# Banks of an attention in two groups: three for score blocks, two neighbouring pairs for maximum blocks

## The chip, the cores and the metric

The kernel runs on one core of a Trainium2 chip. Its time is the device time in microseconds. TensorE (PE, with its weight loads as PEld) multiplies into PSUM, which has eight banks of 512 float32 values per partition. ScalarE (ACT) and VectorE (DVE) read the banks; GpSimd (POOL) works beside them on SBUF, and SyncE (SP) issues most transfers. Each engine runs its own instructions in order, and they wait for each other by semaphores.

## The reference

One transformer layer on x of shape 2 x 2048 x 256: attention with 16 heads of 16 channels and rotary positions, its output projection, a residual and a layer norm; then a mixture of 12 experts (three chosen per token, softmax of their gate logits, GELU between an up and a down product), a residual and a second layer norm. The attention is the part that matters here:

```python
scores = jnp.einsum('bhqd,bhkd->bhqk', q, k) / np.sqrt(HD).astype(np.float32)
attn = jax.nn.softmax(scores, axis=-1)
out = jnp.einsum('bhqk,bhkd->bhqd', attn, v)
...
x = _layernorm(x + _L0_attn_ref(x, ...), axis=-1)
x = _layernorm(x + _L0_ffn_ref(x, ...), axis=-1)
```

## The kernel before

The program has a front (projections, rotation), the attention, an output and routing stage, and the experts. Only the attention is changed.

The attention works on pairs of heads, and for each pair on two halves of the 2048 queries: 32 halves in all. A half is 16 steps, one for each block of 128 keys; there are 512 steps. It is written as a list of events, which TensorE, ScalarE and VectorE each walk through for their own part:

- **ST** (`scores`, L768): one block of 128 keys against 512 queries, 50 rows deep. The two additional rows hold the negated maxima of the queries, so that ScalarE can take the exponential straight from the bank into `probs` (L1017). A step has four: ST0 and ST1 of the first head, ST2 and ST3 of the second.
- **S** (`max_scores`, L746): one block of 128 queries against 512 keys, for the maxima of a later half. Two of them (c = 0 and c = 1) form one pair, of which VectorE takes the maximum along the 1024 keys into `mpart` (`largest_of`, L1142). A step has two pairs; below they are called a0, a1 and b0, b1. When the 32 pairs of a half are through, `largest` (L1124, L1126, L1128) puts the maxima together in three small VectorE instructions.
- **M** (`max_rows`, L755): once in a half, in its step 12, TensorE transposes those maxima into a bank. ScalarE copies them out (`row_of_maxima`, L976), and SP takes them by way of DRAM into the rows that ST of the next half reads.
- **PV** (`pv`, L784): in two parts per step, the product of `probs` and the values of two steps ago, accumulated in `pv_bank`. After each half ScalarE stores that bank (`stored`, L1002), for which the next half's first PV waits.

ST and S of one moment lie in different halves of TensorE's rows (rows 0 to 49 and rows 64 up, or the other way round). Half a step on TensorE, called a half-step below, is ST, S, ST, S, PV.

PSUM's seven ring banks are shared. Every ST, S and M takes a turn in the list's order, and turn n has bank `BANKS[n % 7]` with `BANKS = (0, 4, 1, 5, 2, 6, 3)`. Before it writes, TensorE waits for the reader of turn n - 7 (`free_bank`, L719): since ST and S alternate, an ST waits as a rule for VectorE's reduction of an S, and an S waits for ScalarE's exponential of an ST. M shifts this by one for the seven turns behind it. In one pair out of seven the two banks are not neighbours, and `largest_of` takes them in two instructions (L1145, L1146). `pv_bank` is the eighth bank.

In step 12 of a half the order is ST0, a0, ST1, a1, M, PV part 0, ST2, b0, ST3, b1, PV part 1. The last 22 steps of the attention have no S.

Of the kernel before, what the change touches and what calls it, by code (L numbers as in the profile page):

```python
# [8 lines left out]
X = mybir.AxisListType.X  # L9

P = 128
B, S, D = 2, 2048, 256
# [20 lines left out]
ST = 256  # L33
# [15 lines left out]
def program(nc, x, x_t, w_qk, w_v, w_o, b_qk, b_v, b_o, rope, w_gate, w_exp, b_exp, out):  # L49
    def sb(name, shape, dt=f32):  # L50
        return nc.alloc_sbuf_tensor(name, shape, dt)

    def sem(name):
        return nc.alloc_semaphore(name)
# [23 lines left out]
    mpart = sb("mpart", [P, 2, HPP, QH // P, S // QC])  # L78
# [5 lines left out]
    second = sb("second", [P, 2, 2, QC])  # L84
# [5 lines left out]
    def carve(region, *shape):  # L90
        n = int(np.prod(shape))
        view = region[:, at[0]:at[0] + n]
        at[0] += n
        names = "abcde"[:len(shape)]
        if len(shape) == 1:
            return view
        return view.rearrange(f"p ({' '.join(names)}) -> p {' '.join(names)}",
                              **{k: s for k, s in zip(names, shape)})
# [27 lines left out]
    count = carve(free, E)  # L126
# [7 lines left out]
    first = carve(free, E)  # L134
# [33 lines left out]
    ring = nc.alloc_psum_tensor("ring", [P, 7, QC], f32)  # L168
    banks = [ring[:, i, :] for i in range(7)] + [nc.alloc_psum_tensor("pv_bank", [P, QC], f32)[:, :]]
# [14 lines left out]
    s_aread, s_wread = sem("bank_read_by_scalar"), sem("banks_read_by_vector")  # L184
# [14 lines left out]
    S_LEAD, M_LAG, PV_LAG = 12, 5, 2  # L199
# [30 lines left out]
    def maxima(n):  # L230

        out = [("S", n, c) for c in range(SW // QC)] if n < N_S else []
        done = n - M_LAG
        if done >= 0 and done % PER_HALF == PER_HALF - 1 and done < N_S:
            out.append(("M", done // PER_HALF))
        return out

    N_FRONT = PER_HALF + S_LEAD
# [21 lines left out]
    def of_step(g):  # L260

        first, second = [maxima(N_FRONT + 2 * g + k) for k in range(2)]
        cut = [[x for x in m if x[0] == "S"] for m in (first, second)]
        yield ("ST", g, 0)
        yield from cut[0][0:1]
        yield ("ST", g, 1)
        yield from cut[0][1:2]
        yield from [x for x in first + second if x[0] == "M"]
        if g >= PV_LAG:
            yield ("PV", g - PV_LAG, 0)  # L270
        yield ("ST", g, 2)
        yield from cut[1][0:1]
        yield ("ST", g, 3)
        yield from cut[1][1:2]
        if g >= PV_LAG:
            yield ("PV", g - PV_LAG, 1)

    def closing():
        for g in range(N_STEP - PV_LAG, N_STEP):
# [3 lines left out]
    def attention():  # L283
        for g in range(N_STEP):
            yield from of_step(g)
        yield from closing()


    turns, a_turn, reader = {}, {("M", 0): 0}, []
    for event in attention():  # L290
        if event[0] in ("ST", "M"):
            a_turn[event] = len(a_turn)
            reader.append(("scalar", a_turn[event] + 1))
        elif event[0] == "S":
            reader.append(("vector", event[1] + 1))
        else:
            continue
        turns[event] = len(turns)

    BANKS = (0, 4, 1, 5, 2, 6, 3)  # L300

    def bank_of(event):
        if event[0] == "M" and event[1] == 0:
            return 7
        if event[0] == "S" and event[1] < N_FRONT:
            return 3 + 2 * (event[1] % 2) + event[2]
        return BANKS[turns[event] % 7]

    def s_place(n):

        half, i = divmod(n, PER_HALF)
        return half, i // 4, i // 2 % 2, 1 - i % 2
# [23 lines left out]
    with block as blk:  # L336
# [351 lines left out]
        def _(pe):  # L688
# [29 lines left out]

            def free_bank(event):  # L719

                n = turns.get(event)
                if event[0] == "S" and event[1] < N_FRONT:
                    if event[2] == 0 and event[1] >= 2:
                        pe.wait_ge(s_wread, event[1] - 1)
                elif n is None:
                    pass
                elif n < 7:

                    if bank_of(event) >= 3:
                        pe.wait_ge(s_wread, N_FRONT - 1 + (bank_of(event) >= 5))  # L730
                else:
                    who, count = reader[n - 7]
                    pe.wait_ge(s_aread if who == "scalar" else s_wread, count)
                return banks[bank_of(event)]

            def max_scores(event):
                _, n, c = event
                half, t, kh, h = s_place(n)
                p, qh = divmod(half, 2)
                if n % (2 * PER_HALF) == 0 and c == 0:  # L740

                    pe.wait_ge(s_kq[p % 2], 16 * 12 * (p // 2 + 1 + (NCB - 1) * (p % 2 == 0)))
                dst = free_bank(event)
                rows = slice(RW * h, RW * h + ROWS)
                q_at, k_at = QH * qh + P * t, SW * kh + QC * c
                last = nc.tensor.matmul(dst, kq[rows, p % 2, 0, q_at:q_at + P],  # L746
                                        kq[rows, p % 2, 1, k_at:k_at + QC], start=True, stop=True)
                if c == SW // QC - 1:
                    last.then_inc(s_wfull, 1)

            def max_rows(event):
                _, half = event
                pe.wait_ge(s_nm, half + 1)
                dst = free_bank(event)
                nc.tensor.transpose(dst[0:32, 0:P], nm[:, half % 2].rearrange("p h l t -> p (h l t)"), identf[:, :]).then_inc(s_afull, 1)  # L755

            def scores(event):
                _, g, i = event
                half, kt = divmod(g, TPB)
                p, qh = divmod(half, 2)  # L760
                h, c = divmod(i, 2)
                if kt == 0 and i == 0:

                    pe.wait_ge(s_m, 32 * (half + 1))
                dst = free_bank(event)
                rows = slice(RW * h, RW * h + ROWS + 2)
                q_at = QH * qh + QC * c
                nc.tensor.matmul(dst, kq[rows, p % 2, 1, kt * P:(kt + 1) * P],  # L768
                                 kq[rows, p % 2, 0, q_at:q_at + QC], start=True, stop=True).then_inc(s_afull, 1)
# [19 lines left out]
            for event in front_events():  # L789
# [5 lines left out]
                elif event[0] == "V":  # L795
                    _, c, o = event
# [5 lines left out]
                else:  # L802
                    kind, c, o = event
# [281 lines left out]
        def _(dve):  # L1085
# [34 lines left out]
            def largest(half):  # L1120

                slot = half % 2
                dve.wait_ge(s_wread, PER_HALF * (half + 1))
                nc.vector.tensor_reduce(nmax[:, slot], mpart[:, slot], X, ALU.max, negate=True).then_inc(s_nmstep, 1)  # L1124
                dve.wait_ge(s_nmstep, 2 * half + 1)
                nc.vector.tensor_copy(nm[:, slot, :, 0, :].bitcast(f32r), nmax[:, slot]).then_inc(s_nmstep, 1)  # L1126
                dve.wait_ge(s_nmstep, 2 * half + 2)
                nc.vector.tensor_tensor(nm[:, slot, :, 1, :], nmax[:, slot], nm[:, slot, :, 0, :], ALU.subtract).then_inc(s_nm, 1)  # L1128
# [6 lines left out]
            def largest_of(event):  # L1135
                n = event[1]
                half, t, kh, h = s_place(n)
                low, high = sorted(bank_of(("S", n, c)) for c in range(2))
                two = mpart[:, half % 2, h, t, 2 * kh:2 * kh + 2]
                dve.wait_ge(s_wfull, n + 1)  # L1140
                if high == low + 1:
                    nc.vector.tensor_reduce(two, ring[:, low:high + 1, :], X, ALU.max).then_inc(s_wread, 1)  # L1142
                else:

                    nc.vector.tensor_reduce(two[:, 0:1], banks[low], X, ALU.max)  # L1145
                    nc.vector.tensor_reduce(two[:, 1:2], banks[high], X, ALU.max).then_inc(s_wread, 1)  # L1146
                if n % PER_HALF == PER_HALF - 1:
                    largest(half)

            for event in front_events():  # L1150
                if event[0] == "A":
                    _, c, o = event
                    rotate_first(c, o)
                elif event[0] == "S" and event[2] == 1:
                    largest_of(event)

            pieces = {N_FRONT + 2 * (TPB * (piece_half(k) + 2) + 1): k for k in range(6)}
            for event in attention():
                if event[0] == "S" and event[2] == 1:
                    largest_of(event)  # L1160
                    if event[1] in pieces:
                        inverse(pieces[event[1]])
# [302 lines left out]
```

## Time and profile before

| | us |
|---|---|
| median of 3 runs | 2402.59 |
| lowest and highest of them | 2398.0, 2406.66 |
| profiled execution | 2408.94 |
| its span, first to last instruction | 2407.0 |
| granted TensorE clock, mean of the span | 0.945 |

The profiled execution is its own run; times of instructions come from it alone. The attention with its S blocks lies between about 146 and 1411 us of the span, and its steps without S end at about 1468 us. Engines overlap, so busy times are read stretch by stretch. TensorE's matmuls are pipelined: the start of a weight load, from one half-step's first load to the next, shows its pace better than the matmuls' ends, which are modelled.

### The profile page before, as it was taken

What the parts mean: (1) busy time and instruction counts of PE and PEld (TensorE: products, weight loads), DVE (VectorE), ACT (ScalarE), POOL (GpSimd) and SP (SyncE); (2) the same over time, 40 slices, a digit from 0 to 9 for tenths busy, and PEclk for the clock granted to TensorE, in tenths of its full rate; (3) what the DMA queues carried; (4) which work ended last, traced back from release to release, by engine and by line L of the source; (5) the groups of instructions that cost most, each with busy time, mean ns of one, the idle gap of its engine ahead of it and who ended that gap; (6) DMA issues with size and microseconds to landing.
All of it is one profiled execution on the core that took longest, in us unless ns stands there. A gap on an engine that the chain in (4) does not pass through costs nothing.

```text
span 2407.0 us, 51819 instructions
## 1 busy us (share of the span) xinstructions
PE 2209.1 (92%) x18812; PEld 1322.0 (55%) x18812; DVE 2059.6 (86%) x3258; ACT 1765.1 (73%) x3403; POOL 447.8 (19%) x316
## 2 busy tenths in 40 slices
PE   7999999999999999999999996735999999999992
PEld 3433333333333333333333334625999999999992
DVE  4679999999999999999999942655889898989885
ACT  2248888888888888888878884214888888888881
POOL 7540000000000000000220000672222222222222
PEclk9979999999999999999999997657999999999996
DMA  7340222022202240221122000345555554545335
GB/s 236 103 115 5 33 31 33 5 47 35 33 4 33 40 107 10 32 32 23 34 31 33 5 12 22 138 150 166 134 126 163 148 125 125 143 125 160 73 52 155
DMA packets 111904, 185.16 MB, mean 77 GB/s; under 512 B 26048, under 2 KB 84928, under 8 KB 102720
## 3 DMA queue, kind: packets, MB, share of 16 engines
q1 hardware_dynamic: 89376, 153.73, 25.0%
q0 software_dynamic: 21600, 28.46, 6.3%
q8 instruction: 107, 1.75, 0.3%
q10 hardware_dynamic: 768, 0.79, 0.1%
q14 instruction: 53, 0.43, 0.1%
HBM read 193.68 MB, written 58.43 MB: 105 GB/s over the span
## 4 chain that ended last, share of the span: by engine, by line
PE 53%; DVE 35%; POOL 5%; issue 3%; ACT 2%; DMA 1%; SPq 0%; ACTq 0%; POOLq 0%; DVEq 0%
DVE mpart L1142 27%; PE ring L911 14%; PE ring L768 11%; PE pv_bank L784 10%; PE ring L892 7%; PE pv_bank L892 7%; POOL slots L665 3%; DVE mpart L1145 3%; DVE mpart L1146 2%; PE ring L877 1%; PE ring L698 1%; PE ring L746 1%; ACT part L1002 1%; ACT probs L1017 1%; PE ring L693 0%
## 5 line engine op out<-in xcount | busy, mean ns | idle before, releaser
L1017 ACT ACTIVATE probs<-ring 128x512 f32<-128x512 f32 x2048 | 1112.4, 595 | 190.9 <-PE ring L768 68.4
L1142 DVE TENSOR_REDUCE mpart<-ring 128x2 f32<-128x1024 f32 x883 | 1071.3, 1223 | 48.7 <-PE ring L746 45.0
L768 PE MATMUL ring<-kq 50*128 50x512 f32 x2048 | 756.6, 449 | 12.3 <-DVE mpart L1142 8.7
L746 PE MATMUL ring<-kq 48*128 48x512 f32 x2048 | 750.2, 451 | 5.9 <-DVE mpart L1142 5.7
L784 PE MATMUL pv_bank<-probs,v_all 128*32 128x256 f32 x8192 | 662.3, 396 | 6.1 <-ACT part L1002 6.1
L768 PEld LDWEIGHTS ring<-kq 50*128 50x128 f32 x2048 | 306.4, 187 | 444.2 <-DVE mpart L1142 301.3
L911 PE MATMUL ring<-x_r,w_r 128*128 128x256 f32 x2832 | 396.2, 287 | 6.1 <-DVE w_r L1299 4.6
L784 PEld LDWEIGHTS pv_bank<-probs,v_all 128*32 128x32 f32 x8192 | 162.4, 108 | 374.7 <-issue 201.2
L911 PEld LDWEIGHTS ring<-x_r,w_r 128*128 128x128 f32 x2832 | 364.2, 194 | 6.6 <-issue 4.7
L1061 ACT ACTIVATE arena<-ring,bup_sb 128x256 f32<-128x256 f32 x472 | 242.7, 514 | 129.8 <-PE ring L911 127.6
L746 PEld LDWEIGHTS ring<-kq 48*128 48x128 f32 x2048 | 305.0, 187 | 25.7 <-DVE mpart L1142 21.2
L676 POOL DMA_INDIRECT acc<-arena,dest x118 | 190.5, 1615 | 539.2 <-DVE arena L1347 503.3
L892 PE MATMUL ring<-w_r,h_r 128*128 128x256 f32 x1416 | 246.8, 283 | 1.1 <-DVE arena L1347 1.1
L892 PE MATMUL pv_bank<-w_r,h_r 128*128 128x256 f32 x1416 | 246.8, 283 | 0.0
L1062 ACT ACTIVATE h_r<-ring,bup_sb 128x256 fp32r<-128x256 f32 x472 | 245.8, 521 | 0.0
L892 PEld LDWEIGHTS ring<-w_r,h_r 128*128 128x128 f32 x1416 | 203.7, 192 | 1.3 <-DVE arena L1347 1.3
L892 PEld LDWEIGHTS pv_bank<-w_r,h_r 128*128 128x128 f32 x1416 | 203.8, 192 | 0.0
L648 POOL TENSOR_TENSOR attn<-attn,den 128x1024 f32<-128x1024 f32 x6 | 14.3, 2384 | 1007.0 <-DMA den<-inverses 1007.0
L1355 DVE TENSOR_TENSOR h_r<-arena,h_r 128x256 fp32r<-128x256 f32 x472 | 188.5, 421 | 12.9 <-ACT h_r L1062 11.7
L1299 DVE TENSOR_TENSOR w_r<-v_all,w_r 128x1024 fp32r<-128x1024 f32 x118 | 144.1, 1222 | 48.9 <-ACT w_r L1041 48.9
L1305 DVE TENSOR_TENSOR w_r<-v_all,w_r 128x1024 fp32r<-128x1024 f32 x118 | 144.2, 1222 | 30.6 <-ACT w_r L1046 30.6
L1041 ACT ACTIVATE w_r<-v_all 128x1024 fp32r<-128x1024 f32 x118 | 130.0, 1102 | 34.2 <-DMA v_all<-w_exp 34.2
(144 smaller groups left out, 1493.2 us busy)
## 6 DMA issues: line engine op xcount, KB each, us to landing
v_all<-w_exp SPq DMA_DIRECT2D x118, 1024.0 KB
kq<-turned SPq DMA_DIRECT2D x180, 128.0 KB, 6.0
turned<-stage SPq DMA_DIRECT2D x32, 512.0 KB, 3.9
arena<-slots SPq DMA_DIRECT2D x59, 264.0 KB, 3.1
bdn_sb<-b_exp SPq DMA_DIRECT2D x59, 128.0 KB, 2.1
arena<-x_t SPq DMA_DIRECT2D x8, 512.0 KB, 5.9
attn<-part SPq DMA_DIRECT2D x128, 32.0 KB
den<-inverses SPq DMA_DIRECT2D x64, 64.0 KB, 2.3
```

The costliest lines, as they stand in the source:

```text
L676: nc.gpsimd.indirect_dma_start(out=acc, out_offset=bass.IndirectOffsetOnAxis(ap=dest[:, slot, t:t + 1], axis=0), in_=y_sb[:, slot, t, :], ...
L746: last = nc.tensor.matmul(dst, kq[rows, p % 2, 0, q_at:q_at + P], kq[rows, p % 2, 1, k_at:k_at + QC], start=True, stop=True)
L768: nc.tensor.matmul(dst, kq[rows, p % 2, 1, kt * P:(kt + 1) * P], kq[rows, p % 2, 0, q_at:q_at + QC], start=True, stop=True).then_inc(s_afu ...
L784: last = nc.tensor.matmul(banks[7][32 * i:32 * i + VW, cols], v_all[:, p, kt, i // 2, :], probs[:, g % 4, i, cols], start=(kt == 0 and par ...
L892: last = nc.tensor.matmul(banks[6 + t][:, 0:D], h_r[:, slot, a, hc, t * P:(t + 1) * P], w_r[:, slot, b, WUP + hc * D:WUP + (hc + 1) * D], ...
L911: last = nc.tensor.matmul(banks[2 + hc % 4][:, 0:ST], w_r[:, slot, a, c * H + hc * P:c * H + (hc + 1) * P], x_r[:, slot, b, c], start=(c = ...
L1017: nc.scalar.activation(probs[:, g % 4, i, :], bank, ACT.Exp, scale=float(1.0 / np.sqrt(HD))).then_inc(s_aread, 1)
L1061: nc.scalar.activation(h_raw[:, hc], banks[2 + hc % 4][:, 0:ST], ACT.Gelu, bias=bup)
L1062: nc.scalar.activation(h_r[:, slot, 0, hc], banks[2 + hc % 4][:, 0:ST], ACT.Gelu, bias=bup).then_inc(s_gelu, 1)
L1142: nc.vector.tensor_reduce(two, ring[:, low:high + 1, :], X, ALU.max).then_inc(s_wread, 1)
L1305: nc.vector.tensor_tensor(w_r[:, slot, 1, part], w_raw[:, slot, part], w_r[:, slot, 0, part].bitcast(f32), ALU.subtract).then_inc(s_dnlo, 1)
L1355: nc.vector.tensor_tensor(h_r[:, slot, 1, hc], h_raw[:, hc], h_r[:, slot, 0, hc].bitcast(f32), ALU.subtract).then_inc(s_hlo, 1)
```

## The change

The turns over seven banks are replaced by two groups. Banks 0, 1 and 2 go round among ST and M: turn n of these (M of half 0 is turn 0 and keeps bank 7) has bank (n - 1) % 3 and waits for ScalarE to have read turn n - 3. Banks 3 to 6 are two neighbouring pairs: pair n of S has banks 3, 4 or 5, 6 by its parity, as in the front, and its first block waits for VectorE's reduction of pair n - 2; its second block waits for nothing. Each reduction is therefore one instruction over two neighbouring banks, and the two-instruction form (L1145, L1146) is gone. The list of events is written shorter; its order is the same but for one thing: M stands behind the step's first PV part and no longer ahead of it.

```diff
@@ of_step @@
-        cut = [[x for x in m if x[0] == "S"] for m in (first, second)]
-        yield ("ST", g, 0)
-        yield from cut[0][0:1]
-        yield ("ST", g, 1)
-        yield from cut[0][1:2]
-        yield from [x for x in first + second if x[0] == "M"]
-        if g >= PV_LAG:
-            yield ("PV", g - PV_LAG, 0)
-        yield ("ST", g, 2)
-        yield from cut[1][0:1]
-        yield ("ST", g, 3)
-        yield from cut[1][1:2]
-        if g >= PV_LAG:
-            yield ("PV", g - PV_LAG, 1)
+        beside = [x for x in first + second if x[0] == "S"]
+        for i in range(4):
+            yield ("ST", g, i)
+            yield from beside[i:i + 1]
+            if i % 2 and g >= PV_LAG:
+                yield ("PV", g - PV_LAG, i // 2)
+            if i == 1:
+                yield from [x for x in first + second if x[0] == "M"]
@@ banks @@
-    turns, a_turn, reader = {}, {("M", 0): 0}, []
+    a_turn = {("M", 0): 0}
     for event in attention():
         if event[0] in ("ST", "M"):
             a_turn[event] = len(a_turn)
-            reader.append(("scalar", a_turn[event] + 1))
-        elif event[0] == "S":
-            reader.append(("vector", event[1] + 1))
-        else:
-            continue
-        turns[event] = len(turns)
-
-    BANKS = (0, 4, 1, 5, 2, 6, 3)
 
     def bank_of(event):
-        if event[0] == "M" and event[1] == 0:
-            return 7
-        if event[0] == "S" and event[1] < N_FRONT:
+
+        if event[0] == "S":
             return 3 + 2 * (event[1] % 2) + event[2]
-        return BANKS[turns[event] % 7]
+        turn = a_turn[event]
+        return (turn - 1) % 3 if turn else 7
@@ free_bank @@
-                n = turns.get(event)
-                if event[0] == "S" and event[1] < N_FRONT:
+                if event[0] == "S":
                     if event[2] == 0 and event[1] >= 2:
                         pe.wait_ge(s_wread, event[1] - 1)
-                elif n is None:
-                    pass
-                elif n < 7:
-
-                    if bank_of(event) >= 3:
-                        pe.wait_ge(s_wread, N_FRONT - 1 + (bank_of(event) >= 5))
-                else:
-                    who, count = reader[n - 7]
-                    pe.wait_ge(s_aread if who == "scalar" else s_wread, count)
+                elif a_turn[event] >= 4:
+                    pe.wait_ge(s_aread, a_turn[event] - 2)
                 return banks[bank_of(event)]
@@ largest_of @@
-                low, high = sorted(bank_of(("S", n, c)) for c in range(2))
-                two = mpart[:, half % 2, h, t, 2 * kh:2 * kh + 2]
+                at_bank = bank_of(("S", n, 0))
                 dve.wait_ge(s_wfull, n + 1)
-                if high == low + 1:
-                    nc.vector.tensor_reduce(two, ring[:, low:high + 1, :], X, ALU.max).then_inc(s_wread, 1)
-                else:
-
-                    nc.vector.tensor_reduce(two[:, 0:1], banks[low], X, ALU.max)
-                    nc.vector.tensor_reduce(two[:, 1:2], banks[high], X, ALU.max).then_inc(s_wread, 1)
+                nc.vector.tensor_reduce(mpart[:, half % 2, h, t, 2 * kh:2 * kh + 2], ring[:, at_bank:at_bank + 2, :], X,
+                                        ALU.max).then_inc(s_wread, 1)
```

## Rows read from the trace of the kernel before

**Rows 1.** The page's chain that ended last: by engine, by line.

```profile
PE 53%; DVE 35%; POOL 5%; issue 3%; ACT 2%; DMA 1%; SPq 0%; ACTq 0%; POOLq 0%; DVEq 0%
DVE mpart L1142 27%; PE ring L911 14%; PE ring L768 11%; PE pv_bank L784 10%; PE ring L892 7%; PE pv_bank L892 7%; POOL slots L665 3%; DVE mpart L1145 3%; DVE mpart L1146 2%; PE ring L877 1%; PE ring L698 1%; PE ring L746 1%; ACT part L1002 1%; ACT probs L1017 1%; PE ring L693 0%
```

**Rows 2.** Stretches: length, busy (instructions) of PE, PEld, DVE, ACT, POOL; PEclk, DMA.

```profile
300.00:1195.00 895.00, 878.54 (x8498) 327.07 (x8494) 872.38 (x879) 777.73 (x1456) 27.67 (x11) 1.00 0.20 34
1200.00:1216.00 16.00, 10.89 (x83) 3.69 (x77) 13.72 (x11) 7.25 (x15) 16.00 (x4) 0.68 0.00 0
```

**Rows 3.** The chain in order of time, 300 to 341 us: start, length, what.

```profile
306.96 0.69 DVE mpart L1145
307.66 0.60 DVE mpart L1146
...
310.09 4.54 DVE mpart L1142 x4
```

**Rows 4.** Timeline of weight loads, an ordinary half-step and the next one's first load.

```profile
306.16 0.18 PEld L768 LDWEIGHTS ring<-kq 50*128 50x128 f32 x1 [0.41 <-DVE mpart L1142]
...
306.27 0.19 PEld L768 LDWEIGHTS ring<-kq 50*128 50x128 f32 x1
...
307.39 0.18 PEld L768 LDWEIGHTS ring<-kq 50*128 50x128 f32 x1 [0.41 <-DVE mpart L1142]
```

**Rows 5.** Timeline of ScalarE: that half-step's two exponentials, and a `stored`.

```profile
306.69 0.60 ACT L1017 ACTIVATE probs<-ring 128x512 f32<-128x512 f32 x1
307.19 0.59 ACT L1017 ACTIVATE probs<-ring 128x512 f32<-128x512 f32 x1
...
329.39 0.60 ACT L1002 ACTIVATE part<-pv_bank 128x512 f32<-128x512 f32 x1
```

**Rows 6.** Timeline of weight loads: behind `largest` (twice) and behind `stored`.

```profile
311.28 0.18 PEld L768 LDWEIGHTS ring<-kq 50*128 50x128 f32 x1 [0.61 <-DVE mpart L1142]
...
330.04 0.16 PEld L784 LDWEIGHTS pv_bank<-probs,v_all 128*32 128x32 f32 x8 [0.63 <-ACT part L1002]
...
351.79 0.18 PEld L768 LDWEIGHTS ring<-kq 50*128 50x128 f32 x1 [0.67 <-DVE mpart L1142]
```

**Rows 7.** Line L1145 in the attention: count, ns (least, median, most), first and last start.

```profile
L1145 DVE TENSOR_REDUCE mpart<-ring x141: 628/692/694, 149.2 to 1408.5; 128x1 f32<-128x512 f32 x141
```

**Rows 8.** Timeline of weight loads around two M, of halves early and late.

```profile
313.74 0.18 PEld L768 LDWEIGHTS ring<-kq 50*128 50x128 f32 x1 [0.41 <-DVE mpart L1142]
...
314.74 0.09 PEld L755 LDWEIGHTS ring<-identf,nm 128*32 128x32 f32 x1 [0.69 <-issue]
...
315.53 0.18 PEld L768 LDWEIGHTS ring<-kq 50*128 50x128 f32 x1 [0.41 <-ACT mrow L976]
...
315.82 0.18 PEld L746 LDWEIGHTS ring<-kq 48*128 48x128 f32 x1
...
316.81 0.18 PEld L768 LDWEIGHTS ring<-kq 50*128 50x128 f32 x1 [0.41 <-ACT probs L1017]
...
1375.98 0.18 PEld L768 LDWEIGHTS ring<-kq 50*128 50x128 f32 x1 [0.41 <-DVE mpart L1142]
...
1379.10 0.18 PEld L768 LDWEIGHTS ring<-kq 50*128 50x128 f32 x1 [0.41 <-ACT probs L1017]
```

**Rows 9.** Timeline of weight loads around the last M, in steps without S.

```profile
1416.26 0.29 PEld L768 LDWEIGHTS ring<-kq 50*128 50x128 f32 x2 [0.41 <-ACT probs L1017]
...
1417.71 0.29 PEld L768 LDWEIGHTS ring<-kq 50*128 50x128 f32 x2 [0.41 <-ACT probs L1017]
...
1418.94 0.29 PEld L768 LDWEIGHTS ring<-kq 50*128 50x128 f32 x2 [0.41 <-ACT probs L1017]
```

**Rows 10.** Timelines of GpSimd, VectorE and weight loads at GpSimd's four adds of the output bias.

```profile
1198.78 18.08 POOL L657 TENSOR_TENSOR v_all<-v_all,bo_sb 128x2048 f32<-128x2048 f32 x4
...
1203.46 4.43 DVE L1128 TENSOR_TENSOR nm<-nmax,nm 128x16 f32<-128x16 f32 x1
...
1209.08 0.28 PEld L768 LDWEIGHTS ring<-kq 50*128 50x128 f32 x1 [5.59 <-DVE mpart L1142]
```

## The prediction

> **What bounds the kernel now.** The page's chain comes first, and it misleads here: it gives VectorE's reductions 27% of the span and their two-instruction form 5% [rows 1], as if VectorE set the attention's pace. The stretches come next: from 300 to 1195 us TensorE is busy for 878.5 of 895 us, VectorE for 872.4 and ScalarE for 777.7, at a granted clock of 1.00 [rows 2]. Two engines are near full, so only the spacing of instructions decides. Where VectorE has a backlog, four reductions go through in 4.54 us [rows 3], 1.135 us each; in an ordinary half-step the first weight loads lie 307.39 - 306.16 = 1.23 us apart [rows 4], and one reduction belongs to each half-step. VectorE could be quicker by 0.095 us per half-step, and TensorE is what holds it. Nor does TensorE's 1.23 us come from a wait for VectorE: in the last steps, which have no S at all, the first loads are still 1418.94 - 1417.71 = 1.23 us apart [rows 9]. So TensorE's own work sets the pace, and a saving has to come from a place where its first loads are more than 1.23 us apart.
>
> The reader should see three such places in every half of about 40.5 us. Behind `largest` the loads are idle for 0.61 or 0.67 us where 0.41 is usual [rows 4, 6]: 0.20 or 0.26 us are lost, since VectorE is late by its three small instructions. At the half's first PV the wait for `stored` ends late [rows 6]. And around M two half-steps take 316.81 - 313.74 = 3.07 us, late in the attention 1379.10 - 1375.98 = 3.12 us [rows 8], where two ordinary ones take 2.46.
>
> **M's wait goes.** M's turn lies seven behind that of b0 of the step before, so it waits for the reduction that is only just running. It is seen: the four reductions end at 310.09 + 4.54 = 314.63, and M's load comes at 314.74 [rows 3, 8], 1.00 us into its half-step, while ordinary work would have gone on at 0.66. After the change M waits for the exponential of ST3 of the step before, which has long ended, and `largest` ended some five half-steps earlier. M's own price, with nothing to wait for, is seen once: at the last M, without S, the half-step takes 1417.71 - 1416.26 = 1.45 us [rows 9], 0.22 more than 1.23. From the first to the last of the rows on M there are 28 regular passages (232.74 to 1375.98 us); worked out as in [rows 8], the two half-steps take 3.07 to 3.14 us, 3.10 in the mean, so 0.64 over 2.46. At 0.22 each, 28 x (0.64 - 0.22) = 12.0 us go, and 0.4 us for the first M at 192 us, which is of the same kind. The M at 1214 us lies in a stretch of slow clock, and the last one waits for nothing: 0 for both.
>
> Part of the 0.64 is the half-step behind M. There b1 lies seven turns behind a0 of the same step, as M took a turn; its load comes at 315.82, 0.18 us after its neighbour's place (315.53 + 0.11), and the half-step takes 1.28 [rows 8]. In the new order b1 waits for nothing, and b0 for a pair two back.
>
> M's price in its new place, behind PV, is shown by no row. Its lower bound is 0 (all of it under PV), its upper bound 0.44, twice the 0.22 of rows 9 (once on the way out of PV, once on the way into ST). I take 0.22, the nearest row. The Trainium skill, TensorEngine Tiling (Array Packing), Tiling Modes, Key Properties, says that a change of the tiling mode drains the array; M's full-height block lies between two other modes in either place, so by that rule the 0.22 stays and the sum with it, and without it the sum could grow by 29 x 0.22 = 6.4 us. In the trace the 0.22 agrees with the rule, for the old place only.
>
> M issues one copy on ScalarE and, through SP, three transfers of the maxima. They start about 1.23 - 1.00 = 0.23 us later in their half-step. Behind them is time: ST of the next half needs them seven half-steps later, 8.6 us, and no half-step there is over 1.23 today, so 0.23 us more cost nothing.
>
> **Three banks for ScalarE.** The question is whether ST now waits. Each ST needs the exponential three turns back; for ST1 that is the one of the half-step before's ST0. It ends at 306.69 + 0.60 = 307.29 [rows 5]; a release reaches TensorE in 0.05 us (`stored` ends at 329.99, its PV loads at 330.04 [rows 5, 6]), so at 307.34; and ST1's load is due 0.11 us into the next half-step [rows 4], at 307.50. There are 0.16 us to spare. The old order has the same condition: a1, seven turns behind the same ST0, loads beside ST1 and isn't late. So I take 0; a gain is excluded, as nothing waits there today, and what a later release would cost stands under the rivals.
>
> M takes a turn of the three, so ST3 of its step needs ST1's exponential: it ends at 307.78 in [rows 5], 1.62 us into the half-step, 1.67 with the release, and ST3 is due at 1.23 + 0.22 + 0.11 = 1.56. It is 0.11 us late; b1's lateness of 0.18 cost 0.05 [rows 8], so 0 to 0.05 per half, up to 1.5 us. I take 0.
>
> **Two pairs for VectorE.** Before, ST0 and ST2 wait for the reduction two pairs back; now a0 and b0 do, issued beside them in the same moment. For VectorE's lateness behind `largest` nothing changes: if ST0 goes ahead alone, a0 and with it a1 behind it are as late as before, and the half-step ends with a1. Lower bound: all 0.20 us in 28 halves, 5.6 us. I take 0.
>
> **No two-instruction reductions.** There are 141 [rows 7]. They take 0.69 + 0.60 = 1.29 us [rows 3], 0.06 over a half-step, and what hides this is VectorE's 0.095 to spare in the next one. Where the cover is thin, it shows: seven of the 28 losses behind `largest` are 0.26 and not 0.20 [rows 6]. Without splits I take 0.20 for all: 7 x 0.06 = 0.4 us. If VectorE did set the pace, it would be 141 x 0.06 = 8.5 us.
>
> **The sum.** 12.0 + 0.4 + 0.4 = 12.8 us. The profiled execution is 2408.94 us (span 2407.0), and would be 2396.1. It lies 6.4 us above the median of the runs shown, 2402.59; with the same 12.8 us the median becomes 2389.8, my forecast 2390. What follows the attention waits for its last PV, so it all moves forward.
>
> **The rivals.**
> - *The gain is given back at M.* M costs 0.44 in its new place, and ST3's wait is paid at 0.11 in full. For: no row has M behind PV. Against: the 0.22 of [rows 9], and the 0.18 that cost 0.05. Gain 28 x (0.64 - 0.55) = 2.5 us: 2400.
> - *VectorE sets the pace after all*, as the chain has it. Then M's wait was time in which VectorE worked on anyway, and only the splits go: 8.5 us, 2394. Against: 1.135 us each with a backlog.
> - *GpSimd's adds.* At 1203 us a `largest` instruction is stuck for 4.43 us while GpSimd adds the bias in four instructions of some 4.5 us [rows 10], and TensorE idles 5.6 us. If `largest` came so late, against GpSimd, that it met one more of these, 4.5 us are added: 2394. Against: both follow the same steps, and the shift is below 0.1 us.
> - *Slower: three banks are too few.* If the release of ST1 comes later than I read it, every half-step waits. The attention has some 1020 half-steps, so 0.013 us in each undoes the gain; 0.05 us would give 2390 + 51 = 2441. For: the group loses half a bank's depth. Against: the same condition is met by a1 today. Nor does the clock fall for small pauses: it is 1.00 (2.4 GHz) from 300 to 1195 us with a pause at each M, and falls, to 0.68 in the mean of a stretch, only behind the idle time of [rows 10] [rows 2]. The Trainium skill, TensorE: Matmul & The Clock Gate, section "A second HAM failure mode: psum-queue depth-cycling", tells of a kernel whose cycling through PSUM banks left small pauses that took the clock down to its lower level again and again. By that rule a half-step could take up to twice 1.23 us, and eleven such half-steps would undo the gain; the trace does not agree with it here.
>
> **How the numbers follow.** A measurement of this kernel tells a change from none at about 0.3%, 7.2 us: faster means below 2395.4, slower above 2409.8. Forecast (2383 to 2396 with M at 0 to 0.44): 0.62. Given back at M: 0.17. VectorE: 0.07. GpSimd: 0.08. Slower: 0.06. The forecast's case is faster but for 0.03 of its 0.62, VectorE's too, and GpSimd's half the time: 0.70 faster. Given back counts as the same, with the rest: 0.24. Slower 0.06. The range goes from 2382 (M hidden under PV, and a little of `largest` with it) to 2401 (the first rival, and 1 us over it); the three runs shown lie 8.7 us apart, so it leaves the slower case out.
>
> **What would show it.** Right: M's half-step and the next together near 2.68 us, no wait for VectorE ahead of M; 1.23 us elsewhere; one form of reduction, 1024 times; losses behind `largest` at 0.20. Wrong: weight loads of ST that wait for ScalarE in ordinary half-steps, M's passage still near 3.0, or a half-step shorter than 1.23, which would mean that the pace was not TensorE's.

## The result, and the profile after

The changed kernel takes 2393.46 us (median of 20 runs) against 2405.65 us for the kernel before in its 20: the ratio is 0.9945, with a 95% interval from 0.9926 to 0.9963. That is 13.2 us less by the ratio (8.9 to 17.8 by its interval) and 12.2 between the medians; the sum was 12.8. The forecast of 2390 us started from a median of 2402.59; from 2405.65 the same sum gives 2392.9. The profiled execution takes 2395.64 us where that of before took 2408.94. Single executions of either kernel spread over more than 20 us, in large part for a reason that the experiments below turn up. Ratios leave out a run that lies over 1.5% above the fastest of its kernel, which is one run in all, the 2413.03 us among those of GpSimd's adds.

First, the page's chain that ended last, by engine and by line, against [rows 1]:

```profile
PE 82%; DVE 5%; POOL 5%; issue 3%; ACT 2%; DMA 1%; SPq 0%; ACTq 0%; POOLq 0%; DVEq 0%
PE ring L746 26%; PE pv_bank L762 23%; PE ring L889 14%; PE ring L870 7%; PE pv_bank L870 7%; POOL slots L651 3%; DVE mpart L1118 3%; PE ring L724 1%; PE ring L855 1%; ACT probs L995 1%; ACT part L980 1%; PE ring L684 1%; PE ring L679 1%; DVE stat L1381 0%; DVE halves L1088 0%
```

VectorE's share of the chain falls from 35% to 5%, while the kernel gets only 0.55% faster. The ordinary half-step shows how little this share said: it is 1.23 us long as before. The idle time ahead of ST0's load is 0.41 us in both kernels, and in the steps without S too [rows 4, 9]; only the engine that is named as having ended it has changed, from VectorE to ScalarE. That the chain follows this name, and not a longer wait, is a reading of the two views; no run tests it.

Second, the timeline of TensorE's weight loads around a `largest` and the M behind it (start, length, what; [idle time before and who ended it]). Here ST is L746, S is L724, PV is L762 and M is L733:

```profile
300.83 0.18 PEld L746 LDWEIGHTS ring<-kq 50*128 50x128 f32 x1 [0.41 <-ACT probs L995]
301.02 0.18 PEld L724 LDWEIGHTS ring<-kq 48*128 48x128 f32 x1
...
302.26 0.18 PEld L746 LDWEIGHTS ring<-kq 50*128 50x128 f32 x1 [0.41 <-ACT probs L995]
...
303.49 0.18 PEld L746 LDWEIGHTS ring<-kq 50*128 50x128 f32 x1 [0.41 <-ACT probs L995]
...
304.72 0.09 PEld L733 LDWEIGHTS ring<-identf,nm 128*32 128x32 f32 x1 [0.41 <-issue]
304.93 0.18 PEld L746 LDWEIGHTS ring<-kq 50*128 50x128 f32 x1
...
305.16 0.18 PEld L746 LDWEIGHTS ring<-kq 50*128 50x128 f32 x1
...
306.17 0.18 PEld L746 LDWEIGHTS ring<-kq 50*128 50x128 f32 x1 [0.41 <-ACT probs L995]
```

These answer to [rows 6, 8]. M's load comes 304.72 - 303.49 = 1.23 us into its half-step, where PV ends, and the next ST 0.21 us later. The two half-steps of M take 306.17 - 303.49 = 2.68 us; over the same 28 passages as before they take 2.67 to 2.68 us, against 3.07 to 3.14 with a mean of 3.10. That is 28 x 0.43 = 12.0 us. ST3's load is at 305.16, 0.23 us behind ST2's where 0.11 is usual: it waits for ST1's exponential, 0.12 us late, and the half-step is still 1.24 us long. Behind `largest`, ST0 now goes ahead on time (300.83) and a0 follows at 301.02; the half-step takes 302.26 - 300.83 = 1.43 us, so the 0.20 us is lost as before.

Third, the stretches (length; busy us of PE, PEld, DVE, ACT, POOL; granted clock), against [rows 2]:

```profile
300.00:1100.00 800.00, 796.05 (x7692) 298.46 (x7688) 786.18 (x701) 705.27 (x1319) 20.91 (x8) 1.00 0.20 34
1182.00:1198.00 16.00, 11.29 (x67) 3.81 (x69) 11.77 (x8) 6.10 (x12) 13.61 (x4) 0.61 0.01 2
```

From the attention's first ST load to the first load of its last half-step, this execution takes 1305.6 us (145.37 to 1450.95) and that of before 1319.0 (145.67 to 1464.70): 13.4 us less. M's passages give 12.4 of that with the first one. Two other terms are large and happen nearly to cancel: at the attention's start 7 half-steps run at the lower clock (2.16 us each, 0.93 over 1.23) where 17 did before, and behind GpSimd's adds 12 where 3 did. With what else moved there, the start gives 8.6 us and the adds cost 9.3. The remaining 1.7 us are behind `largest`. First a slow half-step at the start, in the changed kernel; then two stretches of before, the second of which lies at the lower clock:

```profile
164.11 0.29 PEld L746 LDWEIGHTS ring<-kq 50*128 50x128 f32 x1 [0.81 <-ACT probs L995]
...
166.27 0.29 PEld L746 LDWEIGHTS ring<-kq 50*128 50x128 f32 x1 [0.81 <-ACT probs L995]
```

```profile
137.50:147.50 10.00, 8.23 (x30) 4.05 (x30) 8.62 (x9) 3.27 (x6) 7.00 (x6) 1.00 0.31 111
150.00:190.00 40.00, 39.85 (x226) 13.06 (x224) 25.03 (x26) 21.50 (x40) 4.71 (x3) 0.52 0.44 92
```

Behind the adds the lower clock follows an idle time of TensorE of some 5 us. At the start it follows no long one: in the trace of before TensorE is busy for 8.23 of the 10 us ahead of it, and none of its pauses between 120 and 150 us is over 0.7 us.

Three of the 28 half-steps behind `largest` in the trace of before lost not 0.20 or 0.26 us but 0.80 to 0.92. There a small VectorE instruction ran into GpSimd's work on a finished piece of the attention and ended with it, at 513.06 us, where it takes 0.17 alone:

```profile
510.17 2.86 POOL L652 TENSOR_SCALAR attn<-attn,bv_sb 128x1024 f32<-128x1024 f32 x1 [0.18 <-POOL attn L648]
512.16 0.90 DVE L1126 CAST nm<-nmax 128x16 fp32r<-128x16 f32 x1
```

In the changed kernel's trace two of 28 did so, and lost 0.38 and 0.82. That is 1.2 of the 1.7 us; the rest are the seven losses of 0.26.

### The profile page after: what moved, and what is told of

It reads as the page before. It is cut to its first block, busy times and chain, and to the rows that moved or that the text cites. A ratio compares the mean times of both kernels' runs of the same rounds, so it can differ in the third digit from the quotient of the medians.

```text
span 2393.9 us, 51678 instructions
## 1 busy us (share of the span) xinstructions
PE 2213.4 (92%) x18812; PEld 1328.1 (55%) x18812; DVE 2054.6 (86%) x3117; ACT 1765.7 (74%) x3403; POOL 447.7 (19%) x316
## 4 chain that ended last, share of the span: by engine, by line
PE 82%; DVE 5%; POOL 5%; issue 3%; ACT 2%; DMA 1%; SPq 0%; ACTq 0%; POOLq 0%; DVEq 0%
PE ring L746 26%; PE pv_bank L762 23%; PE ring L889 14%; PE ring L870 7%; PE pv_bank L870 7%; POOL slots L651 3%; DVE mpart L1118 3%; PE ring L724 1%; PE ring L855 1%; ACT probs L995 1%; ACT part L980 1%; PE ring L684 1%; PE ring L679 1%; DVE stat L1381 0%; DVE halves L1088 0%
## 5 line engine op out<-in xcount | busy, mean ns | idle before, releaser
L1118 DVE TENSOR_REDUCE mpart<-ring 128x2 f32<-128x1024 f32 x1024 | 1239.8, 1222 | 45.8 <-PE ring L724 41.4
L724 PE MATMUL ring<-kq 48*128 48x512 f32 x2048 | 749.0, 450 | 10.5 <-DVE mpart L1118 10.3
L746 PE MATMUL ring<-kq 50*128 50x512 f32 x2048 | 757.8, 450 | 0.8 <-DMA kq<-maxima 0.5
L762 PE MATMUL pv_bank<-probs,v_all 128*32 128x256 f32 x8192 | 662.8, 396 | 6.1 <-ACT part L980 6.1
L746 PEld LDWEIGHTS ring<-kq 50*128 50x128 f32 x2048 | 311.2, 187 | 421.6 <-ACT probs L995 402.4
L762 PEld LDWEIGHTS pv_bank<-probs,v_all 128*32 128x32 f32 x8192 | 162.9, 109 | 381.8 <-issue 202.4
L724 PEld LDWEIGHTS ring<-kq 48*128 48x128 f32 x2048 | 306.0, 188 | 31.9 <-DVE mpart L1118 27.3
L1328 DVE TENSOR_TENSOR h_r<-arena,h_r 128x256 fp32r<-128x256 f32 x472 | 188.2, 420 | 13.1 <-ACT h_r L1040 12.8
```

Source lines behind the costliest of these rows:

```text
L762: last = nc.tensor.matmul(banks[7][32 * i:32 * i + VW, cols], v_all[:, p, kt, i // 2, :], probs[:, g % 4, i, cols], start=(kt == 0 and par ...
L1118: nc.vector.tensor_reduce(mpart[:, half % 2, h, t, 2 * kh:2 * kh + 2], ring[:, at_bank:at_bank + 2, :], X, ALU.max).then_inc(s_wread, 1)
L1328: nc.vector.tensor_tensor(h_r[:, slot, 1, hc], h_raw[:, hc], h_r[:, slot, 0, hc].bitcast(f32), ALU.subtract).then_inc(s_hlo, 1)
```

## The experiments

**The order alone.** The order of `of_step` from the change (written here in the old form), the seven turns from before:

```diff
         yield from cut[0][1:2]
-        yield from [x for x in first + second if x[0] == "M"]
         if g >= PV_LAG:
             yield ("PV", g - PV_LAG, 0)
+        yield from [x for x in first + second if x[0] == "M"]
```

> The kernel before with M moved behind PV alone; banks by the seven turns as before. Theory (the two bank groups make the gain, the move of M alone none): M, 1.23 us into its half-step, no longer waits, but b1 of the same step still lies seven turns behind a0, as M took a turn; that reduction ends 2.08 us into the passage while b1's place is 1.56, so b1 is 0.5 us late and the second half-step grows by about 0.4: the two half-steps take about 3.05 us, as before (3.10), and the time is within 0.2% of the kernel before. Rival (M only had to be issued later): the passage takes 2.68 us and the time falls by about 12 us, 0.5%.

Ratio 0.9996, interval 0.9977 to 1.0015: no gain. The weight loads of one passage (here M is L749, S is L740):

```profile
304.68 0.18 PEld L762 LDWEIGHTS ring<-kq 50*128 50x128 f32 x1 [0.41 <-DVE mpart L1136]
...
305.91 0.09 PEld L749 LDWEIGHTS ring<-identf,nm 128*32 128x32 f32 x1 [0.41 <-issue]
306.12 0.18 PEld L762 LDWEIGHTS ring<-kq 50*128 50x128 f32 x1
...
306.76 0.18 PEld L740 LDWEIGHTS ring<-kq 48*128 48x128 f32 x1 [0.34 <-DVE mpart L1136]
...
307.75 0.18 PEld L762 LDWEIGHTS ring<-kq 50*128 50x128 f32 x1 [0.41 <-ACT probs L1011]
```

M no longer waits, but the wait reappears at b1: its load comes 0.64 us behind ST2's and VectorE ended the wait. The two half-steps take 307.75 - 304.68 = 3.07 us, 3.11 in the mean of 28. Moving M alone moves the wait to b1.

**The banks alone.** The change with M ahead of PV part 0, as before.

```diff
+            if i == 1:
+                yield from [x for x in first + second if x[0] == "M"]
             if i % 2 and g >= PV_LAG:
                 yield ("PV", g - PV_LAG, i // 2)
-            if i == 1:
-                yield from [x for x in first + second if x[0] == "M"]
```

> The changed kernel with M ahead of PV as in the kernel before; banks in two groups. Theory: M waits for an exponential long ended, so its load comes 0.66 us into its half-step without a wait, costs 0.22 us, and the two half-steps take 2.68 us: 0.5% faster than before, as the whole change. Rival (place and banks are both needed): M's load waits or ST3 behind it does, the passage takes 2.8 us or more, and half or less of the gain is left.

Ratio 0.9948, interval 0.9930 to 0.9966. M (L733) loads 0.66 us into its half-step and costs 0.21:

```profile
300.65 0.18 PEld L746 LDWEIGHTS ring<-kq 50*128 50x128 f32 x1 [0.41 <-ACT probs L995]
...
301.31 0.09 PEld L733 LDWEIGHTS ring<-identf,nm 128*32 128x32 f32 x1 [0.36 <-issue]
301.52 0.16 PEld L762 LDWEIGHTS pv_bank<-probs,v_all 128*32 128x32 f32 x8
...
303.33 0.18 PEld L746 LDWEIGHTS ring<-kq 50*128 50x128 f32 x1 [0.41 <-ACT probs L995]
```

303.33 - 300.65 = 2.68 us: the whole gain, with M in its old place. Of the change's parts, the two bank groups make the gain, and M's place makes no difference beside them. The group of three and the two pairs were not tried one without the other.

**Every reduction split.** The change with all pairs of the attention in two instructions (shortened; the front keeps its one instruction):

```diff
-                nc.vector.tensor_reduce(mpart[...2 * kh:2 * kh + 2], ring[:, at_bank:at_bank + 2, :], X, ALU.max).then_inc(s_wread, 1)
+                nc.vector.tensor_reduce(two[:, 0:1], banks[at_bank], X, ALU.max)
+                nc.vector.tensor_reduce(two[:, 1:2], banks[at_bank + 1], X, ALU.max).then_inc(s_wread, 1)
```

> The changed kernel with every reduction of the attention in two instructions of one bank each. Theory (TensorE sets the pace, and VectorE's spare time in each half-step covers a split): from start to start a split pair takes 0.61 + 0.62 = 1.23 us, no more than a half-step, so half-steps stay at 1.23 to 1.24 us; only the lateness behind the three small instructions no longer goes down, and the loss there grows from 0.20 to at most 0.65 us: 0 to 15 us slower than the change. Rival (VectorE sets the pace): each pair adds at least 0.06 us, half-steps of 1.29 us, 60 us slower or more.

One run takes 2392.41 us, inside the spread of the change's runs. VectorE's timeline with a backlog, behind `largest`:

```profile
296.74 0.68 DVE L1120 TENSOR_REDUCE mpart<-ring 128x1 f32<-128x512 f32 x1
297.35 0.68 DVE L1121 TENSOR_REDUCE mpart<-ring 128x1 f32<-128x512 f32 x1
297.94 0.68 DVE L1120 TENSOR_REDUCE mpart<-ring 128x1 f32<-128x512 f32 x1
```

From pair to pair it is 297.94 - 296.74 = 1.20 us, still under a half-step. Half-steps stay at 1.23; the one behind `largest` takes 1.55 instead of 1.43, which is 0.12 x 28 = 3.4 us by the trace and can't be told in one run. So the two-instruction form, even for all 980 pairs, is nearly free: VectorE's spare time covers it.

**Half of each reduction.** The change with `ring[:, at_bank:at_bank + 2, 0:QC // 2]`: half of the keys are left out of the maximum.

> The changed kernel with each reduction over 256 of the 512 keys of each bank: half of the maximum is left out, to see VectorE's share of the pace alone. Theory (TensorE sets the pace): reductions of some 0.7 us, half-steps of 1.23 us as before, and only the loss of 0.20 us behind the three small instructions goes: about 6 us faster than the change. Rival (VectorE sets the pace, as the chain of the kernel before has it): half-steps get shorter than 1.2 us, and the time falls by 30 us or more.

VectorE is now idle in every half-step, and the half-step doesn't change:

```profile
285.47 0.69 DVE L1118 TENSOR_REDUCE mpart<-ring 128x2 f32<-128x512 f32 x1 [0.49 <-PE ring L724]
286.70 0.69 DVE L1118 TENSOR_REDUCE mpart<-ring 128x2 f32<-128x512 f32 x1 [0.54 <-PE ring L724]
```

```profile
285.90 0.18 PEld L746 LDWEIGHTS ring<-kq 50*128 50x128 f32 x1 [0.41 <-ACT probs L995]
...
287.13 0.18 PEld L746 LDWEIGHTS ring<-kq 50*128 50x128 f32 x1 [0.41 <-ACT probs L995]
```

It stays at 1.23 us with VectorE at little more than half its load, so VectorE does not set the pace, although the chain of the kernel before gave these reductions 27% of the span. ScalarE is no rival either: in the change's trace it is busy for 705.27 of 800 us, and in an ordinary half-step it stands idle for 0.14 us (one exponential ends at 325.28, the next starts at 325.42). That leaves TensorE. The loss of 0.20 us behind `largest` is gone from every half. The one run takes 2367.64 us, 12.1 us less than the second trace of the change below; the expectation was 6. It missed 6.9 us from ahead of the attention, whose first ST loads at 137.47 us instead of 144.38, and 2.1 from behind it. In the attention only 3.1 us are gained, as six more half-steps behind the adds run at the lower clock than in that trace.

**Two banks for ST and M.**

```diff
-        return (turn - 1) % 3 if turn else 7
+        return (turn - 1) % 2 if turn else 7
...
-                elif a_turn[event] >= 4:
-                    pe.wait_ge(s_aread, a_turn[event] - 2)
+                elif a_turn[event] >= 3:
+                    pe.wait_ge(s_aread, a_turn[event] - 1)
```

> The changed kernel with two banks and not three going round among ST and M (the third is left unused); each waits for ScalarE two turns back. Theory (with three, the release comes 0.16 us before ST1's place, and 0.13 us of lateness are taken without loss): ST1 now needs the exponential of the half-step before's ST1, released 1.67 us into that half-step where 1.34 is its place, 0.33 us late; where period and lateness agree (1.23 + 1.67 - period - 0.11 - 0.13 = period) the half-step is about 1.33 us, between 1.28 and 1.45, so 50 to 220 us slower than the change. Rival (three banks are more than is needed): half-steps stay at 1.23 us.

One run takes 2495.91 us, about 100 more than the change. Half-steps alternate:

```profile
1157.42 0.18 PEld L746 LDWEIGHTS ring<-kq 50*128 50x128 f32 x1 [0.41 <-ACT probs L995]
...
1157.85 0.18 PEld L746 LDWEIGHTS ring<-kq 50*128 50x128 f32 x1 [0.24 <-ACT probs L995]
...
1158.85 0.18 PEld L746 LDWEIGHTS ring<-kq 50*128 50x128 f32 x1 [0.41 <-ACT probs L995]
1159.09 0.18 PEld L746 LDWEIGHTS ring<-kq 50*128 50x128 f32 x1
...
1160.08 0.18 PEld L746 LDWEIGHTS ring<-kq 50*128 50x128 f32 x1 [0.41 <-ACT probs L995]
```

1.43 and 1.23 us, a mean of (1160.08 - 1157.42) / 2 = 1.33. The mean was foreseen and the alternation was not, though the expectation's own sum contains it: by that sum two half-steps in a row take 2.66 us together, so that one of 1.23 is followed by one of 1.43. The account of release, place and tolerance holds, and three banks are enough but not many. In this kernel TensorE pauses in every other half-step, and the granted clock stays at full level:

```profile
300.00:1100.00 800.00, 797.62 (x7135) 316.19 (x7127) 732.50 (x654) 654.59 (x1224) 20.91 (x8) 1.00 0.19 31
```

**The change once more.** For a second trace, and then timed again, on another chip than the first experiments.

> The changed kernel once more, unaltered, for a second trace of it. Theory (the number of half-steps at the lower clock after TensorE's two long idle times differs from execution to execution): M's two half-steps take 2.68 us in all halves again, and the half-steps of 2.16 us at the attention's start and behind GpSimd's adds are other in number than the 7 and 11 of the first trace, each worth 0.93 us. Rival (these numbers belong to the kernel): they are the same within one.

> The changed kernel, unaltered, beside the next one on the same chip. Theory: the same ratio to the kernel before as on record, 0.993 to 0.996. Rival (the gain belonged to the first chip): within 0.3% of the kernel before.

M's passages are the same in all halves (2.67 to 2.68). The half-steps at the lower clock are 2 and 3 in number instead of 7 and 12, and this execution takes 2379.70 us; in the trace of the timed repetition they are 11 and 2, and it takes 2387.51. So they differ from execution to execution. At 0.93 us each they make 13.0 of the 15.9 us between the first and the second trace, and 7.4 of the 7.8 between the third and the second: a large part of the spread of the runs. The timed repetition gives 0.9952, interval 0.9931 to 0.9973, as expected.

**GpSimd's adds in pieces.** The largest single loss left is at these adds [rows 10]. In the change's trace a small instruction of VectorE is held there as before:

```profile
1181.24 0.93 DVE L1104 CAST nm<-nmax 128x16 fp32r<-128x16 f32 x1
1182.21 4.43 DVE L1106 TENSOR_TENSOR nm<-nmax,nm 128x16 f32<-128x16 f32 x1
```

```profile
1182.62 0.18 PEld L746 LDWEIGHTS ring<-kq 50*128 50x128 f32 x1 [0.41 <-ACT probs L995]
1187.83 0.28 PEld L724 LDWEIGHTS ring<-kq 48*128 48x128 f32 x1 [5.02 <-DVE mpart L1118]
```

The edit cuts four adds into 32 of an eighth of the size:

```diff
-                rows = x1[:, i * (NT // 4):(i + 1) * (NT // 4), :]
-                nc.gpsimd.tensor_tensor(rows, rows, bo_sb..., ALU.add).then_inc(s_bo, 1)
+                for n in range(i * (NT // 4), (i + 1) * (NT // 4)):
+                    nc.gpsimd.tensor_tensor(x1[:, n, :], x1[:, n, :], bo_sb[:, :], ALU.add).then_inc(s_bo, 1)
...
-                dve.wait_ge(s_bo, j * BT // (NT // 4) + 1)
+                dve.wait_ge(s_bo, (j + 1) * BT)
```

> The changed kernel with GpSimd's four adds of the output bias cut into 32 of an eighth of the size (some 0.6 us each). Theory (VectorE's third small instruction is held for the length of one GpSimd instruction, TensorE idles, its clock falls, and all of this is on the path): the instruction is held for 0.6 us at most, TensorE idles under 1.5 us there, the clock stays up, and the time falls by 8 to 17 us against the change, to a ratio of 0.987 to 0.991 to the kernel before. Rival (that time is made up later): the hold goes away and the time stays within 3 us of the change.

> The 32 small adds without the waits once more, unaltered, for a second trace. Theory (whether VectorE gets in between is decided anew in each execution): holds of under 1 us or of about 19 us, and either is possible. Rival (the first form always lets VectorE in, and the times over 2400 us have another cause): under 1 us.

Ratio 0.9915, interval 0.9880 to 0.9950, just outside the expected 0.987 to 0.991, with times from 2371.80 to 2413.03 us. The held instructions of the first trace, and GpSimd's adds there:

```profile
1176.32 0.67 DVE L1104 CAST nm<-nmax 128x16 fp32r<-128x16 f32 x1
1177.03 0.67 DVE L1106 TENSOR_TENSOR nm<-nmax,nm 128x16 f32<-128x16 f32 x1
```

```profile
1172.76 22.20 POOL L643 TENSOR_TENSOR v_all<-v_all,bo_sb 128x256 f32<-128x256 f32 x32
```

The two instructions take 0.67 us each, where 0.6 at most was expected, and 0.44 and 0.66 in the second trace (2378.64 us). That second trace decides nothing between its theory and its rival, and what the times over 2400 us come from stays open, as none of them was traced. The medians lie 10 us apart, but the interval overlaps that of the change: faster than the kernel before, not clearly faster than the change, and widely spread.

**GpSimd's other work in quarters as well.** The same with the scaling and bias of the six attention pieces in four instructions each.

```diff
-                nc.gpsimd.tensor_tensor(piece_at(k), piece_at(k), den[:, k % 2, :], ALU.mult).then_inc(s_scaled, 1)
+                for q, cut in enumerate(cuts):
+                    ins = nc.gpsimd.tensor_tensor(piece_at(k)[:, cut], piece_at(k)[:, cut], den[:, k % 2, cut], ALU.mult)
+                    if q == N_CUT - 1:
+                        ins.then_inc(s_scaled, 1)
...
```

> The changed kernel with GpSimd's four adds in 32 instructions, and its scaling and bias of the six attention pieces in quarters. Theory (VectorE's small instructions are held as long as the GpSimd instruction that they meet): no small instruction of VectorE is held for over 0.8 us, TensorE loses under 1.3 us at the adds and under 0.3 us elsewhere, and the ratio to the kernel before is 0.987 to 0.992. Rival (that time isn't on the path): the same time as the changed kernel beside it.

This expectation fell: 2407.72 us, ratio 1.0011 (0.9988 to 1.0035), where the change beside it has 2391.78. VectorE's timeline at the adds, and GpSimd's:

```profile
1185.32 0.22 DVE L1110 TENSOR_REDUCE nmax<-mpart 128x16 f32<-128x64 f32 x1
1185.58 19.65 DVE L1112 CAST nm<-nmax 128x16 fp32r<-128x16 f32 x1
1205.26 0.17 DVE L1114 TENSOR_TENSOR nm<-nmax,nm 128x16 f32<-128x16 f32 x1
```

```profile
1183.29 21.90 POOL L651 TENSOR_TENSOR v_all<-v_all,bo_sb 128x256 f32<-128x256 f32 x32
```

One small instruction is held for 19.65 us, not for one GpSimd instruction but for the 28 or so that are left of the 32. The other eleven runs were not traced. GpSimd's own rows overlap: two adds from 1188.79 take 1.44 us together, each 0.76, so the second begins 0.08 us ahead of the first one's end.

**The adds apart.** From that, a theory: VectorE gets in only where GpSimd leaves a gap. The 32 adds, each waiting for the one before (against the kernel with 32 adds):

```diff
                     nc.gpsimd.tensor_tensor(x1[:, n, :], x1[:, n, :], bo_sb[:, :], ALU.add).then_inc(s_bo, 1)
+                    pool.wait_ge(s_bo, n + 1)
```

> The changed kernel with the 32 small adds on GpSimd, each of which waits for the one before to be complete. Theory (a waiting VectorE instruction gets in only where GpSimd's next instruction has not started before the last one ends; without a gap it can be shut out of the whole sequence, as one trace showed with 19.65 us and another did not): with a gap after each add the hold is under 1 us every time, TensorE loses 1.2 us or less there, the clock stays up, and the ratio to the kernel before is 0.986 to 0.992 with no times over 2400 us. Rival (the length of the hold has another cause than the overlap): the hold is several us again, the times spread as without the waits, and the ratio is 0.993 or more.

Ratio 0.9885, interval 0.9863 to 0.9907, with times from 2374.6 to 2379.4 us: the interval lies clear of the change's (0.9926 to 0.9963), so this version beats both kernels, each ratio being to the kernel before timed beside it. It is not told apart from the 32 adds without the waits (0.9880 to 0.9950). GpSimd's rows for the adds, and VectorE's small instructions:

```profile
1180.44 25.99 POOL L643 TENSOR_TENSOR v_all<-v_all,bo_sb 128x256 f32<-128x256 f32 x32
```

```profile
1183.38 0.28 DVE L1105 CAST nm<-nmax 128x16 fp32r<-128x16 f32 x1
1183.70 0.17 DVE L1107 TENSOR_TENSOR nm<-nmax,nm 128x16 f32<-128x16 f32 x1
```

The holds are all but gone (0.17 us is what either instruction takes alone), no half-step behind the adds runs at the lower clock, and GpSimd's 25.99 us instead of 18.09 cost nothing, as VectorE reads the sums only behind the attention, more than 200 us later. The theory as it stands does not hold, though. Without the waits the rows of GpSimd's adds overlap in every trace: by 0.03 us around the small instructions in the first kernel of 32 adds, where each got in behind the add that was running, and by 0.07 to 0.08 in the kernel in which one was held for 19.65 us. A gap lets VectorE in; that it is shut out wherever there is none is not so.

## Why the prediction came out, by its steps

- **What bounds.** Shown for the changed kernel, whose half-step is as long as before: with half of VectorE's work it stays 1.23 us, and with every reduction split as well.
- **M's wait goes.** 0.43 us in each of 28 passages, 12.0 us, as summed. The banks alone make all of it and the order alone makes none. The prediction counted b1's wait behind M as part of the 0.64; the order alone shows that this part is where the wait goes if only M's place is changed.
- **M's price in its new place.** 0.21 us, where 0.22 was taken from the last M; the two ends, 0 and 0.44, did not occur, and the first rival with them. By the Trainium skill, TensorEngine Tiling (Array Packing), Key Properties, a change of the tiling mode drains the array. M stands between PV and a block of ST or S in either place, and the equal price agrees with that. What the 0.21 us consist of is not shown; the weight blocks of M and PV have the same shape, 128x32, so that the mode changes between these two, as the prediction had it, is not shown either.
- **Three banks.** Cost 0, as taken; the two-bank kernel's mean of 1.33 us bears out the account of release (0.05), place and tolerance (0.13) on which that rested. ST3 behind M is 0.12 us late (0.11 was worked out) and costs at most 0.01. The clock stays at 1.00 even with two banks and a pause in every other half-step. So what the Trainium skill, TensorE: Matmul & The Clock Gate, "A second HAM failure mode: psum-queue depth-cycling", tells of a kernel that cycled through banks did not happen in these stretches.
- **The clock.** The prediction had it fall only behind the idle time of [rows 10], and not for small pauses. This step was wrong: the trace of before has it at 0.52 from 150 to 190 us, behind pauses of 0.7 us at most. No term of the sum hung on it; the rival with too few banks leaned on it.
- **Two pairs, and `largest`.** The loss stays at 0.20 us; the 0.26 are gone (26 of 28 half-steps between 1.420 and 1.430), 0.4 us as summed. ST0 does go ahead alone, and wins nothing. The prediction read all 28 losses of before as 0.20 or 0.26 and overlooked the three of 0.80 to 0.92 at GpSimd's work.
- **The two-instruction form was mis-sized.** The step took 1.29 us for a split pair from the chain's pieces, 0.06 over a half-step; with a backlog it is 1.20 from start to start, under a half-step. The sum does not hang on it, as its 0.4 us were read from the losses of 0.26 themselves, but the rival in which VectorE sets the pace had its 8.5 us from there.
- **What the sum left out.** The stretches at the lower clock were taken to stay as they are. Between the two profiled executions they moved by 8.6 us one way and 9.3 the other, and nearly cancel. That the sum meets the 13.4 us of these two traces so closely is luck to that extent. The ratio of 20 runs of each kernel averages over such shifts, and its interval holds 12.8 us, but it is wide. The rival of GpSimd's adds did not occur: the two small instructions took 0.93 and 4.43 us there, after 0.84 and 4.43 before.

## What to carry to other kernels

When banks go round among several readers in one ring, a turn inherits the wait of whichever reader stands n turns back, and one extra turn shifts all of them: a rare block here waited for a reduction that was only just running. Give each reader its own group, and work out for each how much earlier its release comes than its place. And read an engine's pace from the spacing of first instructions, with a stretch where the suspected partner is absent as the check; the chain's shares changed from 35% to 5% here without a change of pace.

## What was not expected of the hardware

A short VectorE instruction that met GpSimd's work on SBUF was held, in one trace, for much longer than one GpSimd instruction. The Trainium skill, SBUF — State Buffer, section "SBUF: two separate sides", says that GpSimd and certain VectorE instructions, those with two SBUF inputs among them, share a port pair by an exclusive lock, which whoever starts first holds for the whole instruction. With adds of 4.5 us the trace agrees: 4.43 us. With 32 adds of some 0.75 us back to back the instructions took 0.44 to 0.67 us in two traces of one kernel, and one took 19.65 us in that of another, so the length of one instruction is no bound. With a semaphore wait between the adds it was 0.28 us. What decides between the two cases without the wait stays open. The two kernels differ in GpSimd's instructions ahead of the adds, and each has been traced once or twice. The rows of the adds overlap in both, by 0.03 and by 0.07 to 0.08 us around the instruction, so that an overlap by itself shuts VectorE out is refuted, and that a larger one does is not shown.
